# The last chunk's second MLP product summed in two PSUM banks, one for each half of its tokens

## The diff under test

For chunk 3, each of its four second products is made in two halves of 256 tokens. The first half goes to columns 0 to 255 of bank 7, the second to columns 256 to 511 of bank 6, which chunk 2 used. The last product increments `s_w2` after each half, and the two additions of `add_out(3)` wait for 16 and 17. The first product of chunk 3 now waits for `s_out` at 6, where it waited for 4 before: both additions of `add_out(2)` have to be through.

```diff
--- before.py
+++ after.py
@@ -790,18 +790,35 @@
                     nc.tensor.matmul(out, w_hi, h2_lo[:, c, :], start=False, stop=False)
                     nc.tensor.matmul(out, w_lo, h2_hi[:, c, :], start=False, stop=True).then_inc(s_w1, 1)
 
+            def last_out(n):
+                m = n % MT
+                for i in range(BC):
+                    at = slice(i * N, (i + 1) * N)
+                    out = bank[:, 7 - i, at]
+                    if n >= SPLIT_PAIRS:
+                        mm = nc.tensor.matmul(out, w_mlp[:, 2 * MLP + m * C:2 * MLP + (m + 1) * C],
+                                              gated[:, n % GB, at], start=False, stop=(m == MT - 1))
+                    else:
+                        w_hi, w_lo = (w_parts[:, 3 * j + 2, m * C:(m + 1) * C] for j in range(2))
+                        nc.tensor.matmul(out, w_hi, gated_hi[:, n % GB, at], start=(m == 0), stop=False)
+                        nc.tensor.matmul(out, w_lo, gated_hi[:, n % GB, at], start=False, stop=False)
+                        if i == 0:
+                            pe.wait_ge(s_gated_lo, n + 1)
+                        mm = nc.tensor.matmul(out, w_hi, gated_lo[:, n % GB, at], start=False, stop=False)
+                    if i == 1 or m == MT - 1:
+                        mm.then_inc(s_w2, 1)
+
             def mlp_out(n):
                 c, m = divmod(n, MT)
                 pe.wait_ge(*((s_gated_hi, n + 1) if n < SPLIT_PAIRS else (s_gated, n + 1)))
                 if n == 0:
                     pe.wait_ge(s_od, B)
                 if m == 0 and c >= 2:
-                    pe.wait_ge(s_out, BC * (c - 1))
+                    pe.wait_ge(s_out, BC * (c - 1 if c < NC - 1 else c))
+                if c == NC - 1:
+                    last_out(n)
+                    return
                 out = bank[:, 6 + c % 2, :]
-                if n >= SPLIT_PAIRS:
-                    nc.tensor.matmul(out, w_mlp[:, 2 * MLP + m * C:2 * MLP + (m + 1) * C], gated[:, n % GB, :],
-                                     start=False, stop=(m == MT - 1)).then_inc(s_w2, 1)
-                    return
                 w_hi, w_lo = (w_parts[:, 3 * j + 2, m * C:(m + 1) * C] for j in range(2))
                 nc.tensor.matmul(out, w_hi, gated_hi[:, n % GB, :], start=(m == 0), stop=False)
                 nc.tensor.matmul(out, w_lo, gated_hi[:, n % GB, :], start=False, stop=False)
@@ -1239,9 +1256,11 @@
                                                    op1=ALU.subtract).then_inc(s_h2_lo, 1)
 
             def add_out(c):
-                dve.wait_ge(s_w2, MT * (c + 1))
                 for at in range(0, CH, N):
-                    nc.vector.scalar_tensor_tensor(out=out_sb[:, c, at:at + N], in0=bank[:, 6 + c % 2, at:at + N],
+                    last = c == NC - 1 and at > 0
+                    dve.wait_ge(s_w2, MT * (c + 1) + (1 if last else 0))
+                    nc.vector.scalar_tensor_tensor(out=out_sb[:, c, at:at + N],
+                                                   in0=bank[:, 6 if last else 6 + c % 2, at:at + N],
                                                    scalar=vec[:, V_B2:V_B2 + 1], in1=y[:, c, at:at + N],
                                                    op0=ALU.add, op1=ALU.add).then_inc(s_out, 1)
```

## What the kernel has to compute

```python
def _adaln(x, c, norm_w, scale_w, scale_b, shift_w, shift_b):
    sc = silu(c)
    shift = sc @ shift_w.T + shift_b
    scale = clip(sc @ scale_w.T + scale_b + 1.0, 0.1, 10.0)
    norm = maximum(norm(x, axis=-1) * x.shape[-1] ** (-0.5), EPS)
    return x / norm * norm_w * scale[:, None, :] + shift[:, None, :]

def _mlp(x, w1, b1, w2, b2):
    h = x @ w1.T + b1
    x1, x2 = split(h, 2, axis=-1)
    return silu(x1) * x2 @ w2.T + b2

x = x + _attention(_adaln(x, c, ...), attention_mask, qkv_w, proj_w, proj_b)
x = x + _mlp(_adaln(x, c, ...), w1, b1, w2, b2)
```

## Where the time went without the edit

| what | value |
|---|---|
| time, median of 3 runs | 170.63 us (169.99 to 171.02) |
| the profiled execution: time, and its span | 170.57 us, 168.8 us |
| granted TensorE clock, mean | 0.98 |
| TensorE matmuls (PE) | 148.4 us busy (88%) |
| VectorE (DVE) | 141.1 us busy (84%) |
| ScalarE (ACT) | 134.1 us busy (79%) |
| GpSimd (POOL) | 87.0 us busy (52%) |
| stores `out_t` from issue to landing, median | 1.9 us |

### Its profile

How to read it: one execution, slowest core, us unless ns; L and a number is a source line. 1 busy time by engine, 2 the same in 40 slices (tenths; PEclk the granted TensorE clock), 3 DMA queues, 4 the chain that set the end, 5 groups by cost and what they waited for, 6 DMA issues and landing times.

```text
span 168.8 us, 3694 instructions
## 1 busy us (share of the span) xinstructions
PE 148.4 (88%) x1312; PEld 75.2 (45%) x1312; DVE 141.1 (84%) x236; ACT 134.1 (79%) x249; POOL 87.0 (52%) x139
## 2 busy tenths in 40 slices
PE   7878777969999999899979899887989999998992
PEld 7654234413444344334323234332226866785870
DVE  8876999886899999988998898984554999959992
ACT  8489866974899899978999969999778764797740
POOL 8439957391557442947365573363000565426660
PEclk9999999975999999999999999999999999999999
DMA  4857551647102374512021030130220300010103
GB/s 94 259 201 218 147 165 39 180 138 212 40 4 70 94 220 110 148 68 64 6 82 46 6 102 26 31 101 4 67 59 0 115 14 2 0 62 0 62 4 124
DMA packets 15336, 14.28 MB, mean 85 GB/s; under 512 B 2718, under 2 KB 14422, under 8 KB 15318
## 3 DMA queue, kind: packets, MB, share of 16 engines
q1 hardware_dynamic: 13910, 13.12, 25.7%
q0 software_dynamic: 1408, 0.93, 2.1%
HBM read 4.34 MB, written 3.15 MB: 44 GB/s over the span
## 4 chain that ended last, share of the span: by engine, by line
PE 39%; DVE 26%; ACT 15%; issue 12%; POOL 6%; DVEq 0%; POOLq 0%; ACTq 0%
DVE neg_max L1182 16%; PE bank L739 12%; ACT p_exp L1033 9%; PE bank L646 7%; POOL gated_lo L549 6%; PE bank L718 5%; PE bank L677 2%; PE bank L789 2%; PE bank L593 1%; DVE k_stack L1092 1%; PE bank L790 1%; PE bank L791 1%; DVE xn L1308 1%; ACT h L897 1%; ACT o_den L882 1%
## 5 line engine op out<-in xcount | busy, mean ns | idle before, releaser
L1182 DVE TENSOR_REDUCE neg_max<-bank 128x2 f32<-128x512 f32 x128 | 81.4, 686 | 8.3 <-PE bank L646 6.6
L1033 ACT ACTIVATE p_exp<-bank 128x512 f32<-128x512 f32 x128 | 69.3, 596 | 11.8 <-PE bank L718 10.5
L739 PE MATMUL bank<-p_exp,v_all 128*25 128x256 f32 x512 | 41.6, 399 | 0.7
L549 POOL TENSOR_TENSOR gated_lo<-rs,gated_hi 128x512 fp32r<-128x512 f32 x14 | 18.4, 1312 | 26.4 <-ACT gated_hi L1062 25.0
L646 PE MATMUL bank<-k_stack,q_stack 62*128 62x256 bf16 x256 | 25.8, 278 | 6.6 <-DVE neg_max L1182 4.3
L718 PE MATMUL bank<-q_stack,k_stack 64*128 64x256 bf16 x256 | 25.6, 276 | 5.3 <-ACT p_exp L1033 5.3
L526 POOL DMA_DIRECT2D q_stack<-max_rows x32 | 17.7, 555 | 18.2 <-ACT max_rows L982 13.5
L646 PEld LDWEIGHTS bank<-k_stack,q_stack 62*128 62x128 bf16 x256 | 8.4, 94 | 31.8 <-DVE neg_max L1182 26.5
L718 PEld LDWEIGHTS bank<-q_stack,k_stack 64*128 64x128 bf16 x256 | 11.4, 97 | 14.0 <-ACT p_exp L1033 8.9
L739 PEld LDWEIGHTS bank<-p_exp,v_all 128*25 128x25 f32 x512 | 9.5, 103 | 16.7 <-issue 8.4
L510 POOL CAST max_parts<-neg_max 128x16 bf16<-128x16 f32 x16 | 3.1, 196 | 21.8 <-DVE neg_max L1182 21.8
(11 more groups left out here) (122 smaller groups left out, 221.0 us busy)
## 6 DMA issues: line engine op xcount, KB each, us to landing
q_stack<-parts SPq DMA_DIRECT2D x18, 128.0 KB
k_stack<-parts SPq DMA_DIRECT2D x18, 128.0 KB
o_rows<-o_sb SPq DMA_DIRECT2D x8, 256.0 KB, 2.1
o_den<-o_rows SPq DMA_DIRECT2D x8, 128.0 KB, 3.2
o_num<-o_rows SPq DMA_DIRECT2D x8, 128.0 KB, 3.0
out_t<-o_num SPq DMA_DIRECT2D x8, 128.0 KB, 1.9
back<-back_w SPq DMA_DIRECT2D x1, 832.0 KB, 8.5
x_sb<-x_t SPq DMA_DIRECT2D x3, 256.0 KB, 5.3
```

The lines of the kernel that those rows point to most:

```text
L549: nc.gpsimd.tensor_tensor(gated_lo[:, n % GB, :], gated[:, n % GB, :], gated_hi[:, n % GB, :].bitcast(F32), ALU.subtract).then_inc(s_gated ...
L739: mm = nc.tensor.matmul(bank[32 * j:32 * j + V_WINDOW, 6 + b % 2, half * N:(half + 1) * N], v_all[:, b, t, :, :].rearrange("p h w -> p (h ...
L1033: nc.scalar.activation(p_exp[:, u % 4, par, :, :], bank[:, RING + v % RING, :].rearrange("p (t q) -> p t q", t=KT), ACT.Exp, scale=D ** -0 ...
L1182: nc.vector.tensor_reduce(out=neg_max[:, k % 2, :, par, g], in_=bank[:, n % RING, :].rearrange("p (t k) -> p t k", t=KT), axis=AX.X, op=AL ...
```

## On the chip

Slower: a run takes 1.7% more time than it did.

| | before | after |
|---|---|---|
| time, median | 170.43 us (6 runs, 169.83 to 171.02) | 174.11 us (6 runs, 172.27 to 175.79) |
| ratio, 95% interval | 1 | 1.0172 (1.013 to 1.0214) |
| profiled execution: time, span | 170.57 us, 168.8 us | 172.9 us, 171.1 us |
| granted TensorE clock, mean | 0.98 | 0.986 |
| matmuls busy | 148.4 us (88%) | 147.5 us (86%) |

The change made the kernel slower by 1.7%, about 2.9 us by the ratio.

A forecast was written before the change was run, and what follows sets the result against it. TensorE was taken to set the end, now held up by VectorE's additions of chunk 2: 2.8 us late less 0.4 us overlap is 2.4 us, so 170.63 + 2.4 = 173.0 us, 172.3 to 174.3 eight times in ten.

The forecast's parts named there:

- The wait binds: Pair 12's first product needs bank 6, so both additions of chunk 2; it starts near 165.0 instead of 162.19, 2.8 us late.
- a weight load of about 0.2 us ahead of the first product: After VectorE's additions end at 164.75 us, TensorE reacts 0.05 us later and needs about 0.2 us for the load.
- the strongest way to no loss: Chunk 2's additions run ahead of pair 15's gated product, giving 170.6 us; VectorE's program order forbids it; within 0.5% had 4%.
- The gain of the halving: At the end, the first addition runs under the second half's last matmul; worth at most 0.43 us, one addition.
- Weight loads: In the halved second products, twice the loads cost little: about 0.12 us per matmul with its load, half of 0.23 us.
- each half would take the load's 0.19 us: Danger in pairs 12 and 13: twelve half matmuls bound by their loads, 0.19 us each, end up to 1 us later.
- The sum: At the last addition's end: the late start less the overlapped addition, 2.8 - 0.4 = 2.4 us later.
- the store behind it by the same: The last store, behind the final additions, moves by the same 2.4 us as they do.
- a fall of the clock in TensorE's new gap: While TensorE waits before pair 12 its clock may fall, adding about 1 us or more.
- the overlap: The first half ends 0.43 us ahead of the second, so the two last additions follow on each other; 0.4 us is subtracted.

## Looking back

### Why the prediction was right on the time, and what it missed

The change puts the second half of the last chunk's sum into the PSUM bank that chunk 2 used, so TensorE must wait for VectorE's two additions of chunk 2, and those stand in VectorE's program behind the gated product of pair 15, the last of the 16. That wait is the main cause of the loss: TensorE's first product of the last chunk started 2.71 us late, and the last addition ended 2.48 us late. 173.0 us were forecast (172.3 to 174.3), 174.11 us measured. As a loss that is 2.4 us forecast, against 2.9 us by the ratio of 1.0172 and 3.7 us between the medians.

- **The wait binds.** Forecast: the first product of the last chunk starts 2.8 us late. Measured, from the start of pair 15's gated product: 2.71 us late, after 2.55 us of idling. The forecast put a weight load of about 0.2 us ahead of the first product; its record started only 0.03 us behind that of the load. With that wait alone added to the kernel before, the time was 175.3 us beside 170.77 us (ratio 1.0279); with the halving kept and the second half in a bank that is free, it was 170.46 us (ratio 1.0005, 0.9967 to 1.0043). The wait is enough for the loss, and without it there is none.
- **Its length comes from VectorE's order.** With chunk 2's additions moved ahead of pair 15's gated product, TensorE idled 1.08 us, and the ratio was 1.0074 (1.0032 to 1.0116). The forecast had named this order as the strongest way to no loss, at 170.6 us. That price was wrong: it took 172.01 us, 1.24 us above the kernel before beside it, as TensorE still started 1.27 us late.
- **The gain of the halving.** Forecast 0.4 us. Beside the wait it was 0.35 us: 5.95 us from the start of pair 15's gated product to the end of the last addition without halves, 5.60 us with them. Without the wait it was only 0.17 us, and no gain shows in the time. There the twelve halved fp32r products took 1.56 us instead of the 1.37 us of six whole ones, in good part because the first half of pair 13 needs the low part of its gated product earlier, and GpSimd finished it only at 161.47 us, 0.06 us before the load that goes with it.
- **Weight loads.** The forecast held that doubling them costs little, and named as a danger that each half would take the load's 0.19 us. The halves followed each other every 0.12 us (164.06, 164.18, 164.30 us), each with a load of its own whose record lasts 0.19 us. The Trainium skill, TensorE: Matmul & The Clock Gate, section "LDWEIGHTS (loading the stationary operand)", has a load take its columns divided by 1.2 in ns, which for 128 columns gives an estimate of 107 ns. The spacing of 0.12 us lies a little above it, the record of 0.19 us well above it; which of product and load sets the spacing isn't shown.
- **The sum.** 2.8 - 0.4 = 2.4 us were forecast for the end of the last addition; 2.48 us were measured. The wait with whole products cost 2.83 us, and the halving gave 0.35 us of it back.
- **The step that failed: "the store behind it by the same".** In two of three profiles of the change the last store took 2.9 us to land instead of 2.0 us at most, so in the first profile the end came 0.85 us later still. In both, a fetch of instructions of about 16 KB ran beside that store; in the six profiles of all kernels in which it didn't, the last store was in time.
- **What was only in the range: the clock.** The forecast named a fall of the clock in TensorE's new gap as an addition of about 1 us or more. One of three profiles of the change had a fall, behind the gap and not in it: from about 166 us the granted clock was at the lower of its two levels, and the last f32 products and additions took 4.10 us instead of 2.41 us, 1.69 us more.

The measured time lies within the forecast range, 0.2 us from its upper end, and what the forecast summed up, the wait less the overlap, accounts for 2.48 us of the loss. With the late store and the fall of the clock the rest could be made up, but how often each comes wasn't measured, and they may not be all: with the wait alone the median was 4.53 us above the kernel before, where its profile shows 2.83 us and neither of the two. That executions differ by over 3 us isn't peculiar to the change. The kernel before took 169.18 to 173.44 us in 19 executions, and in seven of the profiles the start of pair 15's gated product, which lies ahead of all that was changed, varied from 161.57 to 163.23 us.

Whether the idle gap brings that fall stays open. The clock fell about 4 us after TensorE had gone idle and 1.5 us after it had started again; in four other profiles with a gap of 1.08 to 2.55 us it didn't fall before the last product was done. The Trainium skill, TensorE: Matmul & The Clock Gate, section "Part 1: The HAM clock gate", says that "the default state is throttled, and activity releases the throttle", by which a gap is a reason for a fall; of the five profiles with a gap one had such a fall. The gap filled with ten useless matmuls gave a median of 173.09 us against 174.23 us for the change beside it, which points that way, but the ranges (171.4 to 174.83 and 172.28 to 174.97 us) overlap.

### What to carry to other kernels

When an accumulator is moved to another buffer, look up who last reads that buffer and where that reader stands in its engine's program: a read that was off the critical path is pulled onto it, and here it made the first product start 2.7 us late, against 0.4 us that could be won at best. Before giving up the idea, look for a buffer whose last reader is already through; one was free here, and with it the cost was gone. Compare from a fixed point just ahead of the change, since what runs before it can shift by a microsecond from one profile to the next.

### What the runs showed of the hardware

- A 16 KB fetch of instructions beside a 128 KB store to HBM went with 2.9 us to landing for that store, against at most 2.0 us without it (two profiles against six). An estimate from the shares: 9.2% of 16 engines over 0.8 us are 1.2 us of one DMA engine for the fetch, which is of the size of the delay of 0.9 us. The fetch came between 160 and 163 us in the kernel before, in the one with the second half in bank 1 and in the one with the gap filled, and at 168 us or later in all five profiles in which TensorE had a gap of 1.08 us or more ahead of the last chunk's first product. Which engine's instructions it carries, and what starts it, wasn't tried.
- The two last additions took 0.87 or 0.88 us together when their input was one bank, and 0.92 us at the full clock with one half in each of two banks: the second started 0.43 us behind the first, where it was 0.41 us or less. Whether that is the bank or a short wait for the second half's last product wasn't tried.
- At a granted clock of 1.00, fp32r matmuls of 256 columns, each with its own 128x128 load, started every 0.12 us.
